# A message-passing network on one core: b2 added in place in PSUM, slot rows laid side by side in three regions, and the first stretch of targets with its ten sorted units first

## The chip, the cores and the metric

One core of one Trainium2 chip runs the whole program. The metric is the device time of one execution in microseconds (us); less is better. Engines are called as in the profile: PE (TensorE matmul), PEld (its weight load), DVE (VectorE), ACT (ScalarE), POOL (GpSimd), SP (SyncE, which here only issues DMAs).

## What is computed

A graph of 5000 nodes with 128 features and 165000 edges sorted by target goes through six layers, then a residual and a layer norm:

```
for l in range(6):
    W   = ssp(edge_attr @ mlp_w1[l] + mlp_b1[l]) @ mlp_w2[l] + mlp_b2[l]     # ssp(x) = softplus(x) - log 2
    W   = W * C[:, None]                                                    # cutoff by edge length
    xf  = h @ conv_w1[l]
    msg = xf[src] * W
    agg = segment_sum(msg, dst, 5000)
    h   = h + (ssp(agg @ conv_w2[l] + conv_b2[l]) @ lin_w[l] + lin_b[l])
out = layernorm(x + h)
```

## The kernel before

**Units.** The edges are cut into 323 units of 512 (four tiles of 128). They are taken in 14 windows of 23 units. In each window the first 10 units are re-sorted by source block (a block is 125 nodes, 40 blocks): block b gets one tile of 128 slots, so ten "sorted" units of four tiles, and what does not fit goes to one "spill" unit of three tiles. The 13 other units of a window, and one behind the last window, stay as they are ("near"). `steps` (L87 to L97) is the order in which a layer goes through them, 337 units: in each window near and sorted ones alternate, the spill unit stands in the middle of the near ones.

**Where xf[src] comes from.** For a sorted unit PE multiplies a one-hot (`pick`) with the three bf16 parts of xf that stay in SBUF (`pick_x`, L1469, 12 matmuls into the one bank `p_xg`). For a near or spill unit POOL issues an indirect DMA per tile that gathers rows of xf from HBM into one of 8 `xg` buffers (L787 to L798); these 197 units of a layer, 774 tiles, are called gathered here. POOL waits ahead of a layer's first gather until all rows of xf are stored (L786), and from the ninth gathered unit on until `msg_done` of the unit eight before (L789).

**Preparation, once, ahead of the layers.** `prep_order` (L515 to L549) is one list that every engine walks. For every window DVE ranks its edges (`rank` to `rank_slots`, L1010 to L1073); ACT and SP load attributes, PE turns them (`rec`, L1425), ACT puts records of 104 floats together (4 of meta: source within its block, relative target, cutoff, source; then 100 attributes), and POOL scatters them into `slot_rows` in HBM (L778). SP has filled a window's part of `slot_rows` with zeros before (`zero_slots`, L574 to L581). About a window later SP reads each slot unit back (`back`, L594 to L604, four rows of 416 B for each partition, 128 rows apart); PE turns it (`post`, L1434), ACT copies it, DVE makes the one-hots times cutoff (`hots`, L1136) and the pick one-hots, and SP stores all three in HBM. When all of it has landed, DVE sets a flag and all engines enter the layers.

**A layer** (`near()` of each engine, two layers in a loop turn). For each unit u PE runs `lin` of u+2 (edge_attr @ w1 into `p_lin`), `edge_w` of u (@ w2 into `p_w`, two banks by turns), `scatter` of u-1 (one-hot matmul into `p_near` or `p_win`), then `pick_x` of u. ACT makes abs, exp and log of u+2. DVE runs, in this order:

```
edge_ssp(m, p, u + 1)      # L1202
bias_w(m, p, u)            # L1193: w_edge (SBUF) = p_w (PSUM) + b2
message(m, p, u)           # L1217: msg = w_edge * xg, or w_edge * p_xg
if near(u - 1): add_near   # L1229: agg_t += p_near
```

At the end of a window `add_window` (L1238) adds `p_win` to the aggregate; this happens 84 times, 14 a layer, 24 units apart, and serves below as a clock of the layer. Ten node groups of 500 nodes (`node_part`, five parts each) are put in as soon as their targets are complete, at units 48, 72, 120, 144, 192, 216, 240, 288 and 312; the tenth runs behind the last unit, with nothing beside it. The next layer's first `pick_x` waits for the split parts of all ten groups (L1472). SP's loads stand in program order, each waiting until its buffer is free.

Of the kernel before, what the change touches and what calls it, by code (L numbers as in the profile page):

```python
# [12 lines left out]
P = 128  # L13
# [37 lines left out]
ZERO_PARTS = 4  # L51
SLOT_BUFS = 4
# [16 lines left out]
def gnn_resnorm(nc, edges, x_t, x_rows, src_idx, dst_idx, edge_len, attr_t, weights, b2_rows, out):  # L69
# [13 lines left out]
    assert src_blocks * TILE == SORTED * UNIT and SPILL == 1 and wins % 2 == 0  # L83
# [5 lines left out]
    for w in range(wins):  # L89
# [36 lines left out]
    def width(u):  # L126
        return tiles_at(u) * TILE
# [33 lines left out]
    slots = wins * slot_units * UNIT  # L161
    slot_rows = nc.dram_tensor("slot_rows", [slots, REC], F32, kind="Internal").ap()
# [5 lines left out]
    with ExitStack() as ctx:  # L168
# [46 lines left out]
        with ExitStack() as before:  # L215
# [23 lines left out]
            block_no = early("block_no", [P, wt])  # L239
            pairs = early("pairs", [P, wt, wt], BF16)  # L240
# [78 lines left out]
        slots_zeroed = [sem(f"slots_zeroed{i}") for i in range(2)]  # L319
# [196 lines left out]
        for n in range(max(-(-len(sort_units) * slot_units // SORTED) + 2 * SORTED, 96)):  # L516
            w, i = divmod(n, SORTED)
            if n < len(sort_units):
# [3 lines left out]
                if i == 2 and w + 1 < wins:  # L522
                    prep_order.append(("zero", w + 1))
# [30 lines left out]

        def picks_before(q):
            return q // slot_units * SORTED + min(q % slot_units, SORTED)

        @block.sync
        def _(sp):
# [14 lines left out]
            def zero_slots(w):  # L574
                rows = slot_rows[w * slot_units * UNIT:(w + 1) * slot_units * UNIT, :]
                if w >= 2:
                    sp.wait_ge(slots_zeroed[w % 2], 16 * ZERO_PARTS * (w // 2))
                for part in range(ZERO_PARTS):
                    some = slot_units * UNIT // ZERO_PARTS
                    sp.dma_start(rows[part * some:(part + 1) * some, :].rearrange("(p r) c -> p (r c)", p=P), zeros[:, :]  # L580
                                 ).then_inc(slots_zeroed[w % 2], 16)  # L581
# [3 lines left out]
            for what, n in prep_order:  # L585
# [8 lines left out]
                if what == "back":  # L594
# [4 lines left out]
                    if n >= BACK_BUFS:  # L599
                        sp.wait_ge(back_turned, n - BACK_BUFS + 1)  # L600
                        sp.wait_ge(hots_made, n - BACK_BUFS + 1)
                    sp.dma_start(back[n % BACK_BUFS][:, :, :],
                                 slot_rows[n * UNIT:(n + 1) * UNIT, :].rearrange("(t p) c -> p t c", p=P)
                                 ).then_inc(back_loaded[n % BACK_BUFS], 16)  # L604
                if what == "hots_store":
                    sp.wait_ge(hots_made, n + 1)
                    sp.dma_start(slot_hots[n], hots_new[n % HOTS_BUFS][:, :, :].rearrange("p t c -> p (t c)")
                                 ).then_inc(hots_out[n % HOTS_BUFS], 16)
                if what == "store":
                    w, i = slot_list[n]  # L610
                    sp.wait_ge(turned_copied, n + 1)
                    sp.dma_start(slot_attr[n], turned[n % TURNED_BUFS][META:REC, :]).then_inc(attr_out[n % TURNED_BUFS], 16)
# [142 lines left out]
        def _(pool):  # L755
# [61 lines left out]
        def _(act):  # L817
# [16 lines left out]
            for what, n in prep_order:  # L834
# [10 lines left out]
                if what == "post":  # L845
# [4 lines left out]
                    nc.scalar.copy(lo_row[n % TURNED_BUFS][:, :], p_back[n % 2][LO:LO + 1, :])  # L850
                    nc.scalar.copy(turned[n % TURNED_BUFS][0:REC, :], p_back[n % 2][0:REC, :]).then_inc(turned_copied, 1)
# [93 lines left out]
        def _(dve):  # L945
# [23 lines left out]
            real = halves * UNIT_TILES  # L969
            dve.wait_ge(dst_loaded, 16)  # L970
# [666 lines left out]
```

## Time and profile before

| | |
|---|---|
| median of 3 runs | 7259.71 us (7258.52 to 7260.85) |
| the profiled execution | 7271.28 us, span 7269.4 us |
| preparation (up to the first gather) | 0 to 1079 us |
| six layers | 1079 to about 7232 us |
| norm and output | to the end |
| PE busy, share of the span | 6367.2 us, 88% |
| DVE busy | 5102.8 us, 70% |
| POOL busy | 5157.6 us, 71% |
| ACT busy | 4347.5 us, 60% |

In the views, a line of a timeline is start, duration, engine, line of the kernel, operation, output<-inputs, count and, in brackets, the engine's idle time just before it and what released it. Issuing a DMA is not counted as busy, on POOL an indirect DMA is, since its descriptors are made there.

### The profile page before, as it was taken

How to read it: one execution, taken by the hardware profiler on the slowest of the kernel's cores; microseconds unless marked ns; L12 is line 12 of the kernel's file. 1: busy time of each engine (PE TensorE's matmuls, PEld its weight loads, DVE VectorE, ACT ScalarE, POOL GpSimd, SP SyncE). 2: the span in 40 equal slices, each digit the busy share in tenths (PEclk: the TensorE clock that was granted, in tenths of full speed). 3: DMA queues.
4: the chain of work that ended last, by engine and by line, in shares of the span. 5: the costliest groups of instructions: out<-in, count | busy, mean ns of one | idle time of the engine just before them, and what ended most of it. 6: DMA issues, size and time to landing. Idle time of an engine off the chain costs nothing. (4 is left out here: it accounts for less than half of the span.)

```text
span 7269.4 us, 212313 instructions
## 1 busy us (share of the span) xinstructions
PE 6367.2 (88%) x74697; PEld 4966.3 (68%) x74697; DVE 5102.8 (70%) x9045; ACT 4347.5 (60%) x7015; POOL 5157.6 (71%) x5220
## 2 busy tenths in 40 slices
PE   2433349999999999989999899999899999899997
PEld 1222227777777777777777677777677777677775
DVE  7665646777767777767777677777677777677776
ACT  1222226666666666656666666666566666566665
POOL 5555637777767777767777677777677777677774
PEclk7555559999999999999999999999999999999998
DMA  6888877777767777767777676777677776677765
GB/s 187 244 241 248 251 218 213 212 210 213 213 187 208 211 210 212 213 181 210 213 212 213 184 208 204 213 213 211 179 213 210 211 212 206 188 213 211 213 211 183
DMA packets 1062383, 1526.85 MB, mean 210 GB/s; under 512 B 253657, under 2 KB 617629, under 8 KB 1061013
## 3 DMA queue, kind: packets, MB, share of 16 engines
q1 hardware_dynamic: 844054, 1131.96, 50.2%
q0 software_dynamic: 166528, 334.50, 17.8%
q10 hardware_dynamic: 50750, 46.60, 2.1%
q8 instruction: 633, 10.37, 0.6%
q14 instruction: 418, 3.42, 0.1%
HBM read 1299.55 MB, written 215.52 MB: 208 GB/s over the span
## 5 line engine op out<-in xcount | busy, mean ns | idle before, releaser
L795 POOL DMA_INDIRECT xg<-xf_rows,src_all x4392 | 4308.5, 981 | 1553.6 <-issue 1383.0
L1466 PEld LDWEIGHTS p_w<-w_sb,ssp 128*128 128x128 f32 x16008 | 2117.2, 192 | 960.6 <-issue 840.5
L1457 PE MATMUL p_lin<-attr_sb,w_sb 101*128 101x512 f32 (+1 forms) x4048 | 2152.9, 613 | 72.7 <-DVE ssp L1202 27.9
L873 ACT ACTIVATE x_act<-p_lin 128x512 f32<-128x512 f32 (+1 forms) x2024 | 1197.4, 592 | 1668.7 <-PE p_lin L1457 1649.0
L1466 PE MATMUL p_w<-w_sb,ssp 128*128 128x128 f32 x16008 | 2125.5, 275 | 0.0
L1193 DVE TENSOR_TENSOR w_edge<-p_w,b_all 128x512 f32<-128x512 f32 (+1 forms) x2022 | 1379.3, 682 | 590.8 <-PE p_w L1466 519.3
L877 ACT ACTIVATE x_act<-x_act,half_col 128x512 f32<-128x512 f32 (+1 forms) x2024 | 1452.3, 718 | 71.1 <-issue 5.4
L1202 DVE SCALAR_TENSOR_TENSOR ssp<-p_lin,x_act 128x512 f32<-128x512 f32 (+1 forms) x2023 | 1375.2, 680 | 24.4 <-ACT x_act L877 14.8
L875 ACT ACTIVATE x_act<-x_act 128x512 f32<-128x512 f32 (+1 forms) x2024 | 1267.6, 626 | 64.1
L1502 PE MATMUL p_win<-slot_hot,msg 128*128 128x168 f32 x7224 | 1186.5, 307 | 8.9 <-DMA slot_hot<-slot_hots 4.9
L1502 PEld LDWEIGHTS p_win<-slot_hot,msg 128*128 128x128 f32 x7224 | 1049.3, 191 | 10.1 <-DMA slot_hot<-slot_hots 5.1
L1217 DVE TENSOR_TENSOR msg<-w_edge,xg 128x512 f32<-128x512 f32 (+1 forms) x1182 | 809.4, 685 | 266.6 <-DVE w_edge L1193 127.9
L778 POOL DMA_INDIRECT slot_rows<-rec,slot_no x560 | 586.7, 1048 | 409.3 <-ACT rec L843 250.4
L1217 DVE TENSOR_TENSOR msg<-w_edge,p_xg 128x512 f32<-128x512 f32 x840 | 577.4, 687 | 309.0 <-PE p_xg L1476 290.9
L1457 PEld LDWEIGHTS p_lin<-attr_sb,w_sb 101*128 101x128 f32 x4048 | 645.8, 192 | 166.5 <-issue 89.9
L1476 PE MATMUL p_xg<-xf_parts,pick 125*128 125x128 bf16 x10080 | 712.1, 221 | 3.3 <-DVE xf_parts L1268 3.0
L1476 PEld LDWEIGHTS p_xg<-xf_parts,pick 125*128 125x128 bf16 x10080 | 575.5, 98 | 39.5 <-issue 3.6
L1491 PE MATMUL p_near<-onehot,msg 128*32 128x32 f32 x35136 | 504.8, 199 | 69.4 <-DVE agg_t L1229 52.0
L1491 PEld LDWEIGHTS p_near<-onehot,msg 128*32 128x32 f32 x35136 | 385.7, 112 | 207.2 <-issue 58.7
L1229 DVE TENSOR_TENSOR agg_t<-p_near,agg_t 128x32 f32 x1098 | 210.9, 192 | 336.6 <-issue 330.0
L1143 DVE TENSOR_SCALAR hots_new<-node_no,back 128x168 f32<-128x168 f32 x616 | 193.3, 376 | 292.0 <-DMA back<-slot_rows 286.3
L1439 PE MATMUL p_xg<-ident,back 128*104 128x128 f32 x308 | 82.2, 423 | 308.8 <-DMA back<-slot_rows 308.8
(147 smaller groups left out, 2438.2 us busy)
## 6 DMA issues: line engine op xcount, KB each, us to landing
slot_hot<-slot_hots SPq DMA_DIRECT2D x844, 336.0 KB
attr_sb<-attr_t SPq DMA_DIRECT2D x1101, 200.0 KB
attr_sb<-slot_attr SPq DMA_DIRECT2D x843, 200.0 KB
pick<-slot_pick SPq DMA_DIRECT2D x844, 125.0 KB
onehot<-near_hot SPq DMA_DIRECT2D x1102, 64.0 KB
xg<-xf_rows,src_all POOLq DMA_INDIRECT x4392
slot_hots<-hots_new SPq DMA_DIRECT2D x154, 336.0 KB, 9.0
slot_rows<-zeros SPq DMA_DIRECT2D x56, 572.0 KB, 7.2
```

The costliest lines, as they stand in the source:

```text
L795: nc.gpsimd.indirect_dma_start(out=xg[g % XG_BUFS][:, t * P:(t + 1) * P], out_offset=None, in_=xf_rows[p], in_offset=bass.IndirectOffsetOn ...
L873: nc.scalar.activation(x, p_lin[s][:, 0:width(u)], ACT.Abs).then_inc(abs_done, 1)
L875: nc.scalar.activation(x, x, ACT.Exp, scale=-1.0).then_inc(exp_done, 1)
L877: nc.scalar.activation(x, x, ACT.Ln, bias=half_col[:, :], scale=0.5).then_inc(ln_done, 1)
L1193: nc.vector.tensor_tensor(w_edge[turn(p, u)][:, 0:width(u)].rearrange("p (t f) -> p t f", f=P), p_w[turn(p, u)][:, 0:width(u)].rearrange(" ...
L1202: nc.vector.scalar_tensor_tensor(out=ssp[s][:, 0:width(u)], in0=p_lin[s][:, 0:width(u)], scalar=0.0, in1=x_act[s][:, 0:width(u)], op0=ALU. ...
L1217: nc.vector.tensor_tensor(msg[turn(p, u)][:, cols], w_edge[turn(p, u)][:, cols], x[:, cols], ALU.mult).then_inc(msg_done, 1)
L1457: nc.tensor.matmul(p_lin[s][:, 0:width(u)], w1[w], attr_sb[j][0:lin_rows, 0:width(u)], start=True, stop=True).then_inc(lin_done, 1)
L1466: mm = nc.tensor.matmul(p_w[s][:, cols], ssp[s][:, cols], w2[p], start=True, stop=True)
L1476: mm = nc.tensor.matmul(p_xg[:, t * P:(t + 1) * P], pick[b % G_BUFS][0:BLOCK, t * TILE:(t + 1) * TILE], xf_parts[p][0:BLOCK, steps[u][2] * ...
L1491: mm = nc.tensor.matmul(p_near[f:f + STRIP, 0:NEAR], msg[s][:, t * TILE + f:t * TILE + f + STRIP], onehot[a % HOT_BUFS][:, t, :], start=(t ...
L1502: mm = nc.tensor.matmul(p_win[:, 0:SPAN], msg[s][:, t * TILE:(t + 1) * TILE], slot_hot[j][:, t, :], start=(u == first_of[w] and t == 0), s ...
```

## The change

1. **b2 in place.** For near and spill units DVE writes p_w + b2 back into the same PSUM bank, and the product reads it there; sorted units still go through `w_edge` in SBUF. `edge_w` now waits for `msg_done` of unit u-2 instead of `w_biased`.
2. **Slots.** `slot_rows` has three regions that the windows use by turns instead of one for each window. Only the three are zeroed, all during window 0 (12 DMAs instead of 56). From window 3 on POOL waits until the window three before has been read back; old records in unused slots are made harmless by a mask `held` on the cutoff. Slots within a unit are numbered so that the four (three) rows of a partition are adjacent: `back` reads one run for each partition. Spill units are stored and read with three tiles instead of four.
3. **Order.** In window 0 the ten sorted units come first, then the 13 near ones and the spill unit; `pick_x` waits only for the split of the node group that its unit reads.

```diff
+        if w == 0:
+            at = range(SORTED)
...
-    slots = wins * slot_units * UNIT
-    slot_rows = nc.dram_tensor("slot_rows", [slots, REC], F32, kind="Internal").ap()
+    slot_rows = nc.dram_tensor("slot_rows", [REGIONS * slot_units * UNIT, REC], F32, kind="Internal").ap()
...
-                if i == 2 and w + 1 < wins:
-                    prep_order.append(("zero", w + 1))
+                if w == 0 and i % 3 == 1 and i // 3 + 1 < REGIONS:
+                    prep_order.append(("zero", i // 3 + 1))
...
-                    sp.dma_start(back[n % BACK_BUFS][:, :, :],
-                                 slot_rows[n * UNIT:(n + 1) * UNIT, :].rearrange("(t p) c -> p t c", p=P)
+                    first = (w % REGIONS * slot_units + i) * UNIT
+                    sp.dma_start(back[n % BACK_BUFS][:, 0:tiles_in(i), :].rearrange("p t c -> p (t c)"),
+                                 slot_rows[first:first + tiles_in(i) * TILE, :].rearrange("(p t) c -> p (t c)", t=tiles_in(i))
...
-                    wait_alone(pool, "pool", slots_zeroed[w % 2], 16 * ZERO_PARTS * (w // 2 + 1))
+                    if w < REGIONS:
+                        wait_alone(pool, "pool", slots_zeroed[w], 16 * ZERO_PARTS)
+                    else:
+                        wait_alone(pool, "pool", back_turned, (w - REGIONS + 1) * slot_units)
+                        wait_alone(pool, "pool", hots_made, (w - REGIONS + 1) * slot_units)
...
+                stepped(nc.vector.tensor_reduce(four_no[:, :], at_least[:, :, UNIT_TILES:src_blocks:UNIT_TILES], AX.X, ALU.add))
+                stepped(nc.vector.tensor_scalar(held[:, w, 0:src_blocks], p_near[:, held_at], row_no[:, :], None, ALU.is_gt))
...
-                    out=slot_f[:, :], in0=block_no[:, :], scalar=float(TILE), in1=rank_of[:, :], op0=ALU.mult, op1=ALU.add))
+                    out=slot_f[:, :], in0=rank_of[:, :], scalar=float(UNIT_TILES), in1=block_no[:, :], op0=ALU.mult, op1=ALU.add))
+                stepped(nc.vector.scalar_tensor_tensor(
+                    out=slot_f[:, :], in0=four_no[:, :], scalar=float(UNIT - UNIT_TILES), in1=slot_f[:, :],
+                    op0=ALU.mult, op1=ALU.add))
+                stepped(nc.vector.tensor_scalar(held[:, w, src_blocks:], slot_at[:, :], p_near[:, src_blocks + 1:src_blocks + 2],
+                                                None, ALU.is_lt))
...
+                    nc.vector.tensor_tensor(c[:, 0:some], back[j][:, 0:some, CUT], held[:, w, at:at + some],
+                                            ALU.mult).then_inc(cut_masked, 1)
+                    dve.wait_ge(cut_masked, n + 1)
...
+            def weights_of(s, u):
+                return w_edge[s] if is_sorted(u) else p_w[s]
...
-                        w_edge[turn(p, u)][:, 0:width(u)].rearrange("p (t f) -> p t f", f=P),
-                        p_w[turn(p, u)][:, 0:width(u)].rearrange("p (t f) -> p t f", f=P),
+                        weights_of(s, u)[:, 0:width(u)].rearrange("p (t f) -> p t f", f=P),
+                        p_w[s][:, 0:width(u)].rearrange("p (t f) -> p t f", f=P),
                         b2_all[:, bass.ds(2 * m + p, 1), :].to_broadcast([P, tiles_at(u), P]), ALU.add).then_inc(w_biased, 1)
...
-                    nc.vector.tensor_tensor(msg[turn(p, u)][:, cols], w_edge[turn(p, u)][:, cols], x[:, cols], ALU.mult
+                    nc.vector.tensor_tensor(msg[s][:, 0:width(u)], weights_of(s, u)[:, 0:width(u)], x[:, 0:width(u)],
...
-                nc.tensor.matmul(p_near[:, 0:src_blocks], below[:, :], block_sum_b[:, :], start=True, stop=True
+                nc.tensor.matmul(p_near[:, 0:src_blocks], below[:, :], block_sum_b[:, :], start=True, stop=True)
+                nc.tensor.matmul(p_near[:, held_at], ones_b[:, :], block_sum_b[:, :], start=True, stop=True
...
-                    pe.wait_ge(w_biased, freed(m, p, u, 2))
+                    pe.wait_ge(msg_done, freed(m, p, u, 2))
...
-                    pe.wait_ge(xf_split, m * (2 * groups) + groups * (p + 1))
+                    pe.wait_ge(xf_split, m * (2 * groups) + (groups * p + steps[u][2] + 1))
```

## Rows read from the trace of the kernel before

**Rows 1.** The page: busy time, then the DMA engines' busy tenths in 40 slices.

```profile
PE 6367.2 (88%) x74697; PEld 4966.3 (68%) x74697; DVE 5102.8 (70%) x9045; ACT 4347.5 (60%) x7015; POOL 5157.6 (71%) x5220
...
DMA  6888877777767777767777676777677776677765
```

**Rows 2.** Lines L795 and L778: min/median/max ns, first and last start; POOL's first gather.

```profile
L795 POOL DMA_INDIRECT xg<-xf_rows,src_all x4392: 940/944/1461, 1079.3 to 7197.2; - x200
...
L778 POOL DMA_INDIRECT slot_rows<-rec,slot_no x560: 952/958/2496, 54.7 to 1003.3; - x187
...
1079.26 0.98 POOL L795 DMA_INDIRECT xg<-xf_rows,src_all  x1 [74.97 <-issue]
```

**Rows 3.** Groups by line: POOL's indirect DMAs in the layers and in the preparation.

```profile
L795 POOL DMA_INDIRECT xg<-xf_rows,src_all x4392 | 4308.5, 981 | 1553.6 <-issue 1383.0 <-DMA xf_rows<-xf_now 141.6 <-DVE msg L1217 29.0
...
L778 POOL DMA_INDIRECT slot_rows<-rec,slot_no x560 | 586.7, 1048 | 409.3 <-ACT rec L843 250.4 <-issue 158.9
L795 POOL DMA_INDIRECT xg<-xf_rows,spill_src x252 | 254.9, 1012 | 76.8 <-issue 76.8
```

**Rows 4.** Timelines of DVE, then of POOL, about 2257 and 2260 us.

```profile
2256.98 0.69 DVE L1217 TENSOR_TENSOR msg<-w_edge,xg 128x512 f32<-128x512 f32 x1 [0.19 <-DVE w_edge L1193]
...
2259.97 0.69 DVE L1217 TENSOR_TENSOR msg<-w_edge,p_xg 128x512 f32<-128x512 f32 x1 [0.23 <-PE p_xg L1476]
...
2257.21 1.28 POOL L795 DMA_INDIRECT xg<-xf_rows,src_all  x1 [0.30 <-issue]
...
2260.05 0.94 POOL L795 DMA_INDIRECT xg<-xf_rows,src_all  x1 [0.30 <-issue]
```

**Rows 5.** Two 24-unit stretches, with and without a node group: length, busy times, clock, DMA.

```profile
2746.90:2818.30 71.40, 70.99 (x874) 56.12 (x873) 53.36 (x92) 49.19 (x77) 54.72 (x55) 1.00 0.72 213
2890.20:2958.40 68.20, 68.15 (x863) 54.60 (x862) 49.89 (x87) 46.53 (x73) 52.35 (x53) 1.00 0.72 209
```

**Rows 6.** DVE timeline: adds of window 13, window 1 (next layer), and the very last.

```profile
2080.76 0.33 DVE L1238 TENSOR_TENSOR agg_t<-p_win,agg_t 128x168 f32 x1 [0.29 <-issue]
...
2248.50 0.33 DVE L1238 TENSOR_TENSOR agg_t<-p_win,agg_t 128x168 f32 x1 [0.29 <-issue]
...
7196.98 0.33 DVE L1238 TENSOR_TENSOR agg_t<-p_win,agg_t 128x168 f32 x1 [0.29 <-issue]
```

**Rows 7.** Timelines of the second layer's start: two products, POOL's first gather, PE's wait.

```profile
2103.88 0.69 DVE L1217 TENSOR_TENSOR msg<-w_edge,p_xg 128x512 f32<-128x512 f32 x1 [0.19 <-DVE w_edge L1193]
...
2111.87 0.76 DVE L1217 TENSOR_TENSOR msg<-w_edge,xg 128x512 f32<-128x512 f32 x1 [5.86 <-DMA xg<-xf_rows,src_all]
...
2105.67 0.94 POOL L795 DMA_INDIRECT xg<-xf_rows,src_all  x1 [30.16 <-DMA xf_rows<-xf_now]
```

**Rows 8.** DVE timeline: three products in a row of sorted, gathered, sorted units.

```profile
2166.82 0.69 DVE L1217 TENSOR_TENSOR msg<-w_edge,p_xg 128x512 f32<-128x512 f32 x1 [0.30 <-PE p_xg L1476]
...
2169.48 0.69 DVE L1217 TENSOR_TENSOR msg<-w_edge,xg 128x512 f32<-128x512 f32 x1
...
2172.69 0.69 DVE L1217 TENSOR_TENSOR msg<-w_edge,p_xg 128x512 f32<-128x512 f32 x1 [0.40 <-PE p_xg L1476]
```

**Rows 9.** The SP queue's packets, MB and share of 16 engines, 200:1000, then 1200:2000.

```profile
q1 hardware_dynamic: 138602, 146.97, 61.4%
...
q1 hardware_dynamic: 85782, 125.10, 49.8%
```

**Rows 10.** Preparation: the zeros' four DMAs of one window, and POOL's wait after.

```profile
604.34 6.61 SPq L580 DMA_DIRECT2D slot_rows<-zeros  x4
...
633.63 0.96 POOL L778 DMA_INDIRECT slot_rows<-rec,slot_no  x1 [15.59 <-ACT rec L843]
```

**Rows 11.** Read-back (KB, us to landing), a reduction's group, and the window 400:600.

```profile
back<-slot_rows SPq DMA_DIRECT2D x154, 208.0 KB, 9.3
...
L1020 DVE TENSOR_REDUCE block_sum_b<-pairs 128x40 bf16<-128x400 bf16 x14 | 13.3, 953 | 0.5
...
400.00:600.00 200.00, 75.50 (x281) 45.50 (x281) 120.66 (x248) 47.13 (x119) 111.87 (x108) 0.51 0.79 233
```

More of the change, by code:

```diff
@@ L51 @@
 ZERO_PARTS = 4
+REGIONS = 3
 SLOT_BUFS = 4
@@ L239, in gnn_resnorm @@
             block_no = early("block_no", [P, wt])
+            four_no = early("four_no", [P, wt])
+            slot_at = early("slot_at", [P, SPILL_TILES])
+            held = early("held", [P, wins, src_blocks + SPILL_TILES])
+            cut_held = [early(f"cut_held{j}", [P, UNIT_TILES]) for j in range(2)]
             pairs = early("pairs", [P, wt, wt], BF16)
@@ L318, in gnn_resnorm @@
         rel_ready = sem("rel_ready")
-        slots_zeroed = [sem(f"slots_zeroed{i}") for i in range(2)]
+        slots_zeroed = [sem(f"slots_zeroed{i}") for i in range(REGIONS)]
+        cut_masked = sem("cut_masked")
         rec_loaded = [sem(f"rec_loaded{j}") for j in range(LOAD_BUFS)]
@@ L969, in _ @@
             real = halves * UNIT_TILES
+            for t in range(SPILL_TILES):
+                stepped(nc.vector.tensor_scalar(slot_at[:, t:t + 1], row_no[:, :], float(SPILL_TILES), float(t), ALU.mult, ALU.add))
             dve.wait_ge(dst_loaded, 16)
@@ L1139, in _ @@
                     dve.wait_ge(back_loaded[j], 16 * (n // BACK_BUFS + 1))
+                    c = cut_held[n % 2]
+                    some, at = tiles_in(i), i * UNIT_TILES
+                    nc.vector.tensor_tensor(c[:, 0:some], back[j][:, 0:some, CUT], held[:, w, at:at + some],
+                                            ALU.mult).then_inc(cut_masked, 1)
                     if n >= HOTS_BUFS:
                         dve.wait_ge(hots_out[k], 16 * (n // HOTS_BUFS))
-                    for t in range(UNIT_TILES):
+                    dve.wait_ge(cut_masked, n + 1)
+                    for t in range(some):
                         last = nc.vector.tensor_scalar(hots_new[k][:, t, :], node_no[:, :], back[j][:, t, REL:REL + 1],
-                                                       back[j][:, t, CUT:CUT + 1], ALU.is_equal, ALU.mult)
+                                                       c[:, t:t + 1], ALU.is_equal, ALU.mult)
                     if i >= SORTED:
-                        last = nc.vector.tensor_copy(spill_src[:, w * SPILL + i - SORTED, :], back[j][:, :, SRC])
+                        last = nc.vector.tensor_copy(spill_src[:, w * SPILL + i - SORTED, 0:some], back[j][:, 0:some, SRC])
                     last.then_inc(hots_made, 1)
@@ L1184, in _ @@
                     dve.wait_ge(stored_j, 16 * len(those[j::len(stored)]))
-            for j in range(2):
-                dve.wait_ge(slots_zeroed[j], 16 * ZERO_PARTS * (wins // 2))
+            for zeroed in slots_zeroed:
+                dve.wait_ge(zeroed, 16 * ZERO_PARTS)
             nc.vector.tensor_reduce(far_flag[:, :], far_parts[:, :], AX.X, ALU.max).then_inc(flag_ready, 1)
+            def weights_of(s, u):
+                return w_edge[s] if is_sorted(u) else p_w[s]
             def near():
@@ L1437, in _ @@
                     pe.wait_ge(back_loaded[n % BACK_BUFS], 16 * (n // BACK_BUFS + 1))
-                    for t in range(UNIT_TILES):
+                    for t in range(tiles_in(slot_list[n][1])):
                         mm = nc.tensor.transpose(p_back[n % 2][0:REC, t * TILE:(t + 1) * TILE], back[n % BACK_BUFS][:, t, :], ident[:, :])
```

24 lines of the change are left out of this document (13 added, 11 removed).

## The prediction, made blind

> **What bounds the kernel now.** The page comes first [rows 1]: PE is busy 88% of the span, and the DMA engines 0.8 in slices 2 to 5 and 0.7 behind them. So there are two stages: the preparation up to 1079 us, in which DMA is the fullest, and six layers, in which PE seems to bound. Then the line of the gathers [rows 2, 3], which corrects that. From the first to the last gather 6118.9 us pass (1079.3 to 7197.2, and 0.95 for the last). POOL's own account of it: 4308.5 + 254.9 = 4563.4 us busy, 1383.0 + 76.8 us of issue, less the 75.0 ahead of the first gather, 141.6 us in five waits for the rows of xf between layers, and 29.0 us in 95 waits for a free buffer. That sums to the 6118.9. POOL never has time to spare inside a layer: 774 tiles at (4563.4 + 1384.8) / 4644 = 1.281 us are 991 us, then 28.3 us until the next layer's rows are stored, and a layer takes (7196.98 - 2080.76) / 5 = 1023.2 us [rows 6]. PE is nearly as full: a 24-unit stretch takes 68.2 us without a node group, with PE busy in 68.15 of them, and 71.4 with one, with PE busy in 70.99, all at the full granted clock, 1.00 [rows 5]. POOL's 55 tiles of such a stretch take 55 x 1.281 = 70.5 us. Both run in step, with POOL ahead by one to three units.
>
> **b2 in place.** Half of the gathers take 0.944 us, but the mean is 0.981 and 1.012 [rows 2, 3]: 4563.4 - 4644 x 0.944 = 179.5 us are excess. One pair out of many shows what it goes with [rows 4]: the gather at 2257.21 took 1.28 us and began 0.23 us into a product whose inputs both lie in SBUF (w_edge, xg); the one at 2260.05 took 0.94 us and began 0.08 us into a product that reads p_xg from PSUM. The 568 gathers behind 1300 us longer than 1.0 us nearly all began inside an operation with two SBUF inputs; 511 of them began in the first 0.5 us of such a product, and of 3869 short ones 11 did. The change takes that second SBUF input from all 1182 gathered products of the six layers; sorted products have one already. The Trainium skill (SBUF — State Buffer, "Who interferes with whom") has two sentences on it. One says that a DVE instruction with two SBUF inputs contends with a GpSimd instruction that reads SBUF; by that the excess goes. The other infers that a tensor_tensor does not stall descriptor generation; by that the excess would stay, which is a rival below. The rows agree with the first.
>
> I take nearly all the excess as gone, so a tile costs 0.944 + 0.30 = 1.247 us: 774 take 965 us, 26 less a layer. How much of it counts is set by who is late next, and that is PE. From window 1 to window 13 a layer has three more windows without a node group and nine with one: 3 x 68.2 + 9 x 71.6 = 849 us if PE alone sets the pace (71.4 [rows 5] and 0.2 for variation). Now it is 1023.2 less the seam from window 13 to window 1 (2080.76 to 2248.50, 167.7), 855.5. So 6 us a layer, and I count 5. The waits themselves cost nothing new. `edge_w` of u waits for the product of u-2, but PE has already waited for it, since scatter of u-2 stands before edge_w of u in its order; behind it are queued scatter and pick_x, who gain and lose nothing. DVE keeps its order and its waits. A write of DVE to PSUM has no row; reads from PSUM cost the same as from SBUF (0.69 both ways [rows 4]). I take 0; bounds are -0.05 us, a tenth of the operation's share, and +0.69, a whole second operation. DVE is busy 53.36 of 71.4 us [rows 5], with some 0.3 of issue at each add, so up to 0.7 us for each of the 14 gathered units would still lie beside PE.
>
> **The order of window 0.** It looks as if it should fill the hole at a layer's start: the first gathered product waits 5.86 us [rows 7]. But POOL starts at the same event as before, 24.9 us behind the last window add (2105.67 - 2080.76), and through window 1 it has the same 106 tiles to issue whatever the order of units. 24.9 + 106 x 1.281 + about 5 us for landing, product and add give 165.7 us, against 167.7 measured: POOL sets the whole seam, and the 5.86 us are repaid nowhere when they go. With the change: 24.9 + 106 x 1.247 + 5 = 162.1. The other side must not be later. A pair sorted-gathered takes 2172.69 - 2166.82 = 5.87 us and 10 s + 14 g = 68.2, so s = 3.49 and g = 2.38 us on PE. Ten sorted first are 34.9 us. In the run of 14 gathered ones DVE is slower than PE: its three operations and add_near take 2.66 us with next to no idle [rows 8], so 37.2 us. From the first product, 23.1 us behind the add [rows 7]: 23.1 + 34.9 + 37.2 + 63.6 (a stretch of 22 units) = 158.8, below POOL's 162.1. So this costs nothing in layers 2 to 6, where POOL's issue covers it; the gain there is the 4 us of faster tiles. SP's queue is passed too: in the ten units it loads 200 + 125 + 336 KB for each 3.5 us, four slots ahead, 14 us for loads that land in some 9 us even in the preparation [rows 11]. In the first layer the cover is gone: POOL starts 10 us before PE and is never waited for, so DVE's 37.2 instead of 14 x 2.38 = 33.3 shows, +4 us, and I add 1 for the eight full buffers. The freed wait of pick_x is worth 0: its product is released by w_edge [rows 7], 0.19 us behind DVE's own chain.
>
> Layers together: 5 x (5 + 4) - 5 = 40 us less.
>
> **The slots.** In the preparation POOL's gap shows the knot: each window SP issues four zero DMAs that take 6.61 us, reads back queue behind them, PE stands in order before the next records, and POOL waits 15.59 us [rows 10]. To price the queue I solve for it from the queue's share of 16 engines x 800 us [rows 9]: 138602 a + 146.97 MB b = 7859 us and 85782 a + 125.10 MB b = 6374 us give a = 9.8 ns a packet and b = 44 us a MB. Removed: 44 of 56 zero DMAs, 25.8 MB and about 11000 packets, (1140 + 110) / 16 = 78 us; `back` with 128 runs instead of 512, 154 x 384 x 9.8 ns / 16 = 36 us; the spill units' fourth tile, 2.7 MB, 7 us. That is 121 us of DMA work, and the engines are about 0.83 busy there (8 tenths and more [rows 1]), so 146 us of time if they bound it. The two early regions now sit in window 0, where no read-back is queued behind them. Added on DVE: a reduction of 360 elements (0.95 us by the nearest, of 400 [rows 11]) and three small operations (0.2 each) a window, 22 us, and a mask of at most 0.25 us for each of 154 units, 38 us, in an engine that is busy 120.66 of 200 us there [rows 11]; the mask's wait holds up four one-hot operations and SP's store behind them by as much. One more matmul a window is nothing. The new wait of POOL for window w-3 cannot bind: its last unit is read back some seven units before. I count 11 us of these as showing: 135 us less. The bounds: at least SP's issue of the zeros alone, 44 x 6.61 / 4 = 73 us, less 20 for DVE, so 53; at most until POOL's scatters bound, 560 x (1.048 + 0.30) = 755 us where they now take 950 [rows 2, 3], so 195 us.
>
> **Sum.** -135 - 40 = -175 us against the profiled 7271.3 (span 7269.4, 1.9 around it); that execution lies 11.6 us above the median of 7259.7, so the median becomes 7085.
>
> **The rivals.**
> - *POOL keeps its long gathers* (the skill's second sentence; or the wait moves to another operation with an SBUF input). Then the layers give only what their order gives, nothing, and the 5 us of the first: 7260 - 135 + 5 = 7130. Against it stands the contrast within [rows 4].
> - *The preparation gives little*: DVE's steps or the landing of reads set its pace, not bytes. 60 us there and 40 in the layers: 7160. For it: reads land only after 9.3 us [rows 11] with three buffers; against it, the gap in [rows 10].
> - *The seam is won too*: the 5.9 us and some 3 of slow clock behind it, 5 x 9 more: 7040. It needs POOL's start to move, which nothing does.
> - *Slower: DVE becomes the bound.* The in-place write to PSUM, and the read behind it, may cost more than 0.7 us a gathered unit. From that point each further 0.1 us costs 14 x 14 x 6 x 0.1 = 118 us; at 0.9 us the layers lose 236 + 20 against 135 won, 7380. No row has a PSUM access of DVE at twice the price.
> - *Nothing happens*: the zeros and reads were hidden by the same DVE chain, and PE alone paces the layers: 7260.
>
> **How the numbers follow.** Forecast 0.55, long gathers stay 0.15, little preparation 0.17, seam won 0.08, slower 0.03, nothing 0.02. The predicted time is the forecast's. The range reaches from 7010 (preparation -180, layers -70) to 7170 (the case of little preparation inside), and leaves out the two last cases and both bounds' ends. A measurement of this kernel can tell about 0.2% from no change, 15 us. Faster by more than that holds the first four cases, 0.95; same 0.02; slower 0.03.
>
> **What would show it.** Gathers: median 0.944 and mean below 0.955, and no long ones beside products. First gather near 945 us instead of 1079. Window 1 of a layer still some 162 us behind window 13 although the first product's wait is gone, and other waits for xg at the end of the run of 14. Stretches of 68 and 71.5 us with no stall later. SP's `back` issues shorter, and no 15 us gap of POOL in a window. I am wrong if the mean gather stays at 0.98, if the seam falls below 155 us, or if the preparation still ends behind 1020.

## The result and the profile after

| | before | after |
|---|---|---|
| median | 7260.28 us (4 runs, 7258.52 to 7262.55) | 7176.43 us (4 runs, 7172.57 to 7181.92) |
| profiled execution, span | 7269.4 us | 7176.1 us |
| first gather (the end of the preparation) | 1079.3 us | 1014.7 us |
| from there to the first layer's add of window 13 | 1001.5 us | 1006.9 us |
| one of the other five layers | 1023.2 us | 1016.7 us |
| in it: seam, window 13 to window 1 (mean of 5) | 169.3 us | 166.2 us |

The ratio is 0.9885, 95% interval [0.9868, 0.9902]: 84 us faster, where the forecast had 175 and its range began at 90. In the spans 93 us went: 64.6 ahead of the first gather, 28.7 behind it.

The page of the changed kernel, busy times and DMA tenths, to be held against [rows 1]:

```profile
PE 6370.1 (89%) x74697; PEld 4964.9 (69%) x74697; DVE 5144.4 (72%) x9244; ACT 4345.8 (61%) x7015; POOL 4999.0 (70%) x5220
...
DMA  6777777777767777667777667777677776677775
```

POOL has lost 159 us, DVE gained 42. Slices 2 to 5 went from 8 tenths to 7: the DMA engines have less to do in the preparation, and yet it shrank by only 6%.

The groups by line of the changed kernel, and its gathers by source (as [rows 2, 3]):

```profile
L808 POOL DMA_INDIRECT xg<-xf_rows,src_all x4392 | 4154.7, 946 | 1670.2 <-issue 1345.8 <-DMA xf_rows<-xf_now 231.2 <-DVE msg L1251 93.3
L791 POOL DMA_INDIRECT slot_rows<-rec,slot_no x560 | 596.9, 1066 | 336.0 <-ACT rec L856 176.5 <-issue 158.3 <-PE p_xg L1474 0.6
L808 POOL DMA_INDIRECT xg<-xf_rows,spill_src x252 | 239.9, 952 | 76.8 <-issue 75.3 <-DVE msg L1251 1.5
...
L808 POOL DMA_INDIRECT xg<-xf_rows,src_all x4392: 940/944/1458, 1014.7 to 7081.9; - x200
```

The mean gather fell from 0.981 to 0.946 us and a spill gather from 1.012 to 0.952, so 169 of the 179.5 us of excess are gone. POOL spends much of what it won on waiting: 231.2 us for xf instead of 141.6, 94.8 for a free buffer instead of 29.0. Its wait for records in the preparation fell by 74 us only, from 250.4 to 176.5.

DVE's groups in the layers. The first two lines are the operations in place, the other two those that sorted units kept:

```profile
L1227 DVE TENSOR_TENSOR p_w<-p_w,b_all 128x512 f32<-128x512 f32 (+1 forms) x1182 | 813.3, 688 | 281.9 <-PE p_w L1501 219.5
L1251 DVE TENSOR_TENSOR msg<-p_w,xg 128x512 f32<-128x512 f32 (+1 forms) x1182 | 806.6, 682 | 209.1 <-DVE p_w L1227 135.1
L1251 DVE TENSOR_TENSOR msg<-w_edge,p_xg 128x512 f32<-128x512 f32 x840 | 577.7, 688 | 354.1 <-PE p_xg L1511 328.4
L1227 DVE TENSOR_TENSOR w_edge<-p_w,b_all 128x512 f32<-128x512 f32 x840 | 576.4, 686 | 290.3 <-PE p_w L1501 289.5
```

The in-place means hold the 84 shorter operations of the spill units. At the full width of 128x512 an add that writes PSUM takes 697 ns (1098 of them) and one that writes SBUF 686 (840). That is 0.01 us a unit, where the forecast had 0 with bounds of -0.05 and +0.69, and the rival in which DVE becomes the bound has nothing under it.

### The profile page after: what moved, and what is told of

Read it like the earlier page. It is cut to its first block and busy times, and to the rows that moved or that the text cites. A ratio compares the mean times of both kernels' runs of the same rounds, so it can differ in the third digit from the quotient of the medians.

```text
span 7176.1 us, 212530 instructions
## 1 busy us (share of the span) xinstructions
PE 6370.1 (89%) x74697; PEld 4964.9 (69%) x74697; DVE 5144.4 (72%) x9244; ACT 4345.8 (61%) x7015; POOL 4999.0 (70%) x5220
## 5 line engine op out<-in xcount | busy, mean ns | idle before, releaser
L808 POOL DMA_INDIRECT xg<-xf_rows,src_all x4392 | 4154.7, 946 | 1670.2 <-issue 1345.8
L889 ACT ACTIVATE x_act<-x_act 128x512 f32<-128x512 f32 (+1 forms) x2024 | 1267.2, 626 | 64.6
L1227 DVE TENSOR_TENSOR p_w<-p_w,b_all 128x512 f32<-128x512 f32 (+1 forms) x1182 | 813.3, 688 | 281.9 <-PE p_w L1501 219.5
L1251 DVE TENSOR_TENSOR msg<-p_w,xg 128x512 f32<-128x512 f32 (+1 forms) x1182 | 806.6, 682 | 209.1 <-DVE p_w L1227 135.1
L791 POOL DMA_INDIRECT slot_rows<-rec,slot_no x560 | 596.9, 1066 | 336.0 <-ACT rec L856 176.5
L1227 DVE TENSOR_TENSOR w_edge<-p_w,b_all 128x512 f32<-128x512 f32 x840 | 576.4, 686 | 290.3 <-PE p_w L1501 289.5
L1492 PEld LDWEIGHTS p_lin<-attr_sb,w_sb 101*128 101x128 f32 x4048 | 642.9, 191 | 169.0 <-issue 94.8
```

The lines of the kernel that those rows point to most:

```text
L808: nc.gpsimd.indirect_dma_start(out=xg[g % XG_BUFS][:, t * P:(t + 1) * P], out_offset=None, in_=xf_rows[p], in_offset=bass.IndirectOffsetOn ...
L889: nc.scalar.activation(x, x, ACT.Exp, scale=-1.0).then_inc(exp_done, 1)
L1227: nc.vector.tensor_tensor(weights_of(s, u)[:, 0:width(u)].rearrange("p (t f) -> p t f", f=P), p_w[s][:, 0:width(u)].rearrange("p (t f) -> ...
L1251: nc.vector.tensor_tensor(msg[s][:, 0:width(u)], weights_of(s, u)[:, 0:width(u)], x[:, 0:width(u)], ALU.mult).then_inc(msg_done, 1)
L1492: nc.tensor.matmul(p_lin[s][:, 0:width(u)], w1[w], attr_sb[j][0:lin_rows, 0:width(u)], start=True, stop=True).then_inc(lin_done, 1)
```

## The experiments

Times are medians. Each kernel ran on one chip with the kernel before, which took 7268, 7264, 7259 and 7256 us in the four groups (7260 beside the changed kernel), and the ratio is against that one; a few us between kernels of different groups are no difference. The stages come from each profile, cut at the first gather and at the adds of windows 13 and 1. Traces with the same preparation put the first gather up to 9 us apart (1014.7, 1015.0 and 1007.8; 1079.3 and 1070.1), so less than that is not read from it.

| kernel | median, ratio with interval | first gather | first layer | layer | seams 1, 3, 5 | seams 2, 4 |
|---|---|---|---|---|---|---|
| before | 7260.3 | 1079.3 | 1001.5 | 1023.2 | 168.0 | 171.3 |
| after | 7176.4, 0.9885 [0.9868, 0.9902] | 1014.7 | 1006.9 | 1016.7 | 164.3 | 169.1 |
| e3 all regions zeroed | 7242.9, 0.9969 [0.9952, 0.9986] | 1075.2 | 1006.8 | 1015.9 | 164.6 | 165.5 |
| e4 old rows | 7170.5, 0.9860 [0.9843, 0.9877] | 1015.0 | 1006.6 | 1017.3 | 164.2 | 168.8 |
| e5 no mask | 7151.8, 0.9850 [0.9833, 0.9866] | 1003.7 | 1002.3 | 1014.0 | 163.9 | 163.3 |
| e6 attributes stored by ACT | 7142.7, 0.9841 [0.9824, 0.9858] | 986.6 | 1006.0 | 1015.6 | 164.6 | 164.5 |
| e9 half of the one-hots stored | 7101.8, 0.9780 [0.9764, 0.9797] | 938.4 | 1000.8 | 1015.0 | 163.5 | 167.4 |
| e2 b2 through SBUF | 7213.4, 0.9920 [0.9904, 0.9937] | 1015.0 | 1011.3 | 1025.1 | 168.6 | 175.1 |
| *old order:* e1 after with it | 7155.8, 0.9845 [0.9829, 0.9861] | 1007.8 | 1002.5 | 1014.6 | 163.1 | 163.8 |
| e8 before, with b2 in place alone | 7215.7, 0.9939 [0.9921, 0.9956] | 1070.1 | 998.0 | 1014.7 | 164.3 | 165.0 |
| e10 e1 and e6 together | 7131.4, 0.9828 [0.9814, 0.9843] | 981.1 | 1000.5 | 1014.2 | 163.2 | 164.3 |
| e11 e10 with old rows | 7116.3, 0.9807 [0.9793, 0.9820] | 964.6 | 1000.6 | 1013.4 | 163.5 | 163.6 |
| e12 e11 less two DVE steps | 7117.1, 0.9808 [0.9792, 0.9824] | 970.6 | 999.2 | 1013.3 | 163.1 | 164.8 |

### The order (e1)

```diff
-        if w == 0:
-            at = range(SORTED)
```

> The changed kernel with the old order of window 0 (near and sorted units by turns), all else as changed. My theory: POOL's issue of the gathers set the start of a layer, so the order was worth nothing in layers 2 to 6 and cost 5 us in the first: total 5 to 10 us less or equal to the changed kernel's 7176, and from window 13 to window 1 of the next layer 162 to 168 us as against 166.3 in the changed kernel. Rival (the seam is won by the order): this kernel is slower by 5 x 5 to 5 x 9 = 25 to 45 us, 7200 to 7220, with a first wait for xg of about 6 us in each layer.

The old order is 20.6 us faster, 10 us more than the theory allowed, and the rival, which had it slower, fell. (By the ratios it is 29 us; e10 against e6, the same edit once more, is 11.) The layers behind the first took 1014.6 instead of 1016.7, the first 1002.5 instead of 1006.9: 15 us, and the other 7 us of the trace lie within what the preparation varies by. Layers that an edit does not touch vary too (e5's take 1014.0 with the new order), so the price of the order is better read from all the kernels with b2 in PSUM. The six with the new order (after, e3, e4, e5, e6, e9) have layers of 1015.8 us and first layers of 1004.9 in the mean, the five with the old one (e1, e8, e10, e11, e12) 1014.0 and 1000.2. That is 1.7 us a layer and 4.7 in the first, 13 us in all. So the order costs time in every layer, and without it the layers would have given 9 us each, as forecast.

DVE's timeline of the changed kernel from the second layer's seam: the add of window 13, the first and the tenth sorted product, then the 12th to 14th gathered one, and the add of window 1.

```profile
2021.63 0.33 DVE L1272 TENSOR_TENSOR agg_t<-p_win,agg_t 128x168 f32 x1 [0.29 <-issue]
...
2044.24 0.69 DVE L1251 TENSOR_TENSOR msg<-w_edge,p_xg 128x512 f32<-128x512 f32 x1 [0.19 <-DVE w_edge L1227]
...
2076.34 0.69 DVE L1251 TENSOR_TENSOR msg<-w_edge,p_xg 128x512 f32<-128x512 f32 x1 [1.05 <-PE p_xg L1511]
...
2107.24 0.69 DVE L1251 TENSOR_TENSOR msg<-p_w,xg 128x512 f32<-128x512 f32 x1
...
2111.22 0.69 DVE L1251 TENSOR_TENSOR msg<-p_w,xg 128x512 f32<-128x512 f32 x1 [1.62 <-DMA xg<-xf_rows,src_all]
...
2117.17 0.69 DVE L1251 TENSOR_TENSOR msg<-p_w,xg 128x512 f32<-128x512 f32 x1 [3.60 <-DMA xg<-xf_rows,src_all]
...
2185.91 0.33 DVE L1272 TENSOR_TENSOR agg_t<-p_win,agg_t 128x168 f32 x1 [0.29 <-issue]
```

The same view of e1 (its lines are numbered two lower): the adds of windows 13 and 1, and the one long wait between them.

```profile
2010.30 0.33 DVE L1270 TENSOR_TENSOR agg_t<-p_win,agg_t 128x168 f32 x1 [0.29 <-issue]
...
2040.81 0.69 DVE L1249 TENSOR_TENSOR msg<-p_w,xg 128x512 f32<-128x512 f32 x1 [5.71 <-DMA xg<-xf_rows,src_all]
...
2172.51 0.33 DVE L1270 TENSOR_TENSOR agg_t<-p_win,agg_t 128x168 f32 x1 [0.29 <-issue]
```

The order does what it is for: ten sorted products from 2044.24, and the 5.86 us of [rows 7] are gone. POOL starts at its old place (2046.14, 24.5 us behind the add), and the 55 tiles of the window's gathered units have been issued at 24.5 + 55 x 1.247 = 93.1 us behind the add. The product that uses the last of them, the 14th gathered one, came at 95.5. From there PE has 23 units and the window's add still to go, and took 68.7 us, as long as a whole stretch (the forecast had 63.6 for it). 95.5 + 68.7 = 164.3. With the old order DVE waited longer for xg in this seam (9.3 us in six waits against 5.2 in two) and yet was through in 162.2, since POOL's and PE's work lay side by side to the end.

Every second seam is slower for another reason. DVE's timeline again, before and after, in the third layer's seam: the add of window 13, an operation that waits for the weights that SP loads anew once in two layers, and the first product.

```profile
3101.47 0.33 DVE L1238 TENSOR_TENSOR agg_t<-p_win,agg_t 128x168 f32 x1 [0.29 <-issue]
...
3130.96 0.15 DVE L1275 TENSOR_SCALAR cb2m<-w_sb 128x1 f32<-128x1 f32 x1 [4.19 <-DMA w_sb<-weights]
...
3132.66 0.69 DVE L1217 TENSOR_TENSOR msg<-w_edge,p_xg 128x512 f32<-128x512 f32 x1 [0.20 <-DVE w_edge L1193]
```

```profile
3037.66 0.33 DVE L1272 TENSOR_TENSOR agg_t<-p_win,agg_t 128x168 f32 x1 [0.29 <-issue]
...
3064.05 0.15 DVE L1309 TENSOR_SCALAR cb2m<-w_sb 128x1 f32<-128x1 f32 x1 [4.14 <-DMA w_sb<-weights]
...
3069.01 0.69 DVE L1251 TENSOR_TENSOR msg<-w_edge,p_xg 128x512 f32<-128x512 f32 x1 [0.20 <-DVE w_edge L1227]
...
3206.85 0.33 DVE L1272 TENSOR_TENSOR agg_t<-p_win,agg_t 128x168 f32 x1 [0.29 <-issue]
```

Here the first product comes 31.2 us (before) and 31.4 us (after) behind the add, not 23.1. From it PE's work takes as long as ever, and this seam comes to 169.2 us. e1's first product in this seam came at 29.4, with 162.8 for the seam: with the interleaved order most of such a delay lies in POOL's shadow. The other kernels bear it out. With the new order a first product at 26.6 and 26.8 us (e5) went with seams of 162.7 and 164.0, one at 29.5 and 29.7 (e6) with 164.6 and 164.4, one at 31.5 (e4, both) with 168.8 and 168.7. Why the start of these seams differs by 5 us between kernels whose layers are alike is open; the wait for the weights itself is 3.6 to 4.3 us in all of them. Over all eleven, the new order costs 0.8 us in an odd seam (164.2 against 163.4) and 2.1 in an even one (166.4 against 164.3).

### b2 (e2, e8)

e2 is the changed kernel with the sum in `w_edge` for all units, e8 the kernel before with the new place alone:

```diff
             def weights_of(s, u):
-                return w_edge[s] if is_sorted(u) else p_w[s]
+                return w_edge[s]
```

> The changed kernel with b2 added into w_edge in SBUF for all units. My theory: the gathers go back to a mean of 0.98 us and POOL paces the layers again, 5 to 7 us a layer longer, 7205 to 7215, the preparation unchanged at 1015. Rival (the in-place write only swaps buffers, and the gathers are short for another reason): mean stays at 0.946 and the time at 7176.

> The kernel before with b2 in place in PSUM for gathered units and nothing else. Preparation stays at 1079; gathers fall to a mean of 0.946; a layer from 1023.2 to about 1014.6 (as in the changed kernel with the old order, whose layers took 1014.6), first layer unchanged: 5 x 8.6 = 43 us less than before, 7217 beside 7260. Rival (half of this came with the other parts): less than 25 us.

Both say the same, and both theories held in the median. Two points they missed: e2's layers lose more than 5 to 7 us, and the first layer has its part too. e2's layers take 8.4 us more and its first one 4.4; e8's take 8.5 less than before and its first one 3.5. The medians agree: e2 is 37 us above the changed kernel (46 in the layers of the traces), e8 49 below the kernel it ran beside. The groups of e2, and then of e8:

```profile
L808 POOL DMA_INDIRECT xg<-xf_rows,src_all x4392 | 4307.9, 981 | 1577.3 <-issue 1380.0 <-DMA xf_rows<-xf_now 138.1 <-DVE msg L1251 59.1
```

```profile
L795 POOL DMA_INDIRECT xg<-xf_rows,src_all x4392 | 4154.8, 946 | 1652.4 <-issue 1342.0 <-DMA xf_rows<-xf_now 231.8 <-DVE msg L1219 78.6
```

The mean follows the place of the sum and nothing else. e2's timelines of DVE and POOL show the pair once more, a gather that began 0.22 us into a product with two SBUF inputs, and the one after it:

```profile
3000.91 0.69 DVE L1251 TENSOR_TENSOR msg<-w_edge,xg 128x512 f32<-128x512 f32 x1 [0.19 <-DVE w_edge L1227]
```

```profile
3001.13 1.30 POOL L808 DMA_INDIRECT xg<-xf_rows,src_all  x1 [0.30 <-issue]
3002.73 0.94 POOL L808 DMA_INDIRECT xg<-xf_rows,src_all  x1 [0.30 <-issue]
```

### The slots (e3, e4, e5)

e3 gives every window its own region again and zeroes all 14, each a window ahead; e4 puts the slots of a partition back 128 rows apart; e5 leaves the mask out.

```diff
-                if w == 0 and i % 3 == 1 and i // 3 + 1 < REGIONS:
-                    prep_order.append(("zero", i // 3 + 1))
+                if i == 2 and w + 1 < wins:
+                    prep_order.append(("zero", w + 1))
```

```diff
-                                 slot_rows[first:first + tiles_in(i) * TILE, :].rearrange("(p t) c -> p (t c)", t=tiles_in(i))
+                                 slot_rows[first:first + tiles_in(i) * TILE, :].rearrange("(t p) c -> p t c", p=P)
```

```diff
-                    nc.vector.tensor_tensor(c[:, 0:some], back[j][:, 0:some, CUT], held[:, w, at:at + some],
-                                            ALU.mult).then_inc(cut_masked, 1)
-                    dve.wait_ge(cut_masked, n + 1)
```

> The changed kernel with slot_rows of 14 windows, each zeroed in its own window as before, adjacent rows and mask kept. My queue model priced the zeros at 78 us of work, 94 of time: preparation ends at 1015 + 94 = 1109. Rival A (SP's issue time of the zeros only): 1015 + 44 x 1.65 = 1088. Rival B (the zeros are mostly absorbed, another chain paces the preparation): under 1050. If rows and mask cost as much as they give, it lands near before's 1079.

> The changed kernel with the old numbering of slots in HBM (rows of a partition 128 apart, so read-back in 512 pieces of 416 B), three regions kept. My queue model: 154 x 384 pieces x 9.8 ns / 16 = 36 us of work, 40 to 45 of time, preparation ends at 1055 to 1060. Rival (the issue of a read-back still takes 1.72 us in the changed kernel, so pieces were never its price): 1015 to 1025, no difference.

> The changed kernel without the mask operation per slot unit and without the two operations that make `held` (it leaves out that unused slots count for nothing). The three regions saved 60 us and adjacent rows 0, so the preparation should be 1015 but for what DVE's additions cost. Theory 1 (DVE's chain is late: read-back landed, mask, one-hots, store): ends 20 to 40 us earlier, 975 to 995. Rival (the pace is the landing of SP's DMAs, DVE's additions lie beside it): 1010 to 1017.

The zeros are worth 60.5 us (1075.2 less 1014.7; 66 in the medians), less than the 94 of the theory and the 73 of its first rival. The adjacent rows are worth nothing (1015.0), as e4's rival said. The mask costs 11 (1003.7), between e5's theory and its rival and little more than the traces vary by. e5's median lies 25 us below the changed kernel's; the other 14 are in its layers, which have no mask in them, above all in the even seams of the section before, and count as chance. The queue's own account says that the engines did get less work from the adjacent rows. SP's queue in 200:900 us (packets, MB, share of 16 engines), for the changed kernel and then for e4:

```profile
q1 hardware_dynamic: 79971, 114.79, 54.3%
```

```profile
q1 hardware_dynamic: 123996, 115.00, 56.9%
```

At the same bytes, 44025 packets fewer save 2.6% of 16 x 700 us, 291 us or 6.6 ns a packet (the forecast had solved 9.8 from two stretches with different work in them). That is 18 us for each engine in the window, and none of it shows in the time. The Trainium skill (DMA: Bandwidth & Descriptors, "Specifications") wants at least 512 B in a transfer for the full rate. The runs of 416 B do cost more engine time here, which agrees with it in direction; what they don't cost is time of this stage, which moves 231 GB/s.

### What the preparation goes by (e6, e9)

e6 moves the stores of the turned attributes from SP's queue to ACT, still one for each unit:

```diff
-                    sp.wait_ge(turned_copied, n + 1)
-                    sp.dma_start(slot_attr[n, :, 0:tiles_in(i) * TILE], turned[n % TURNED_BUFS][META:REC, 0:tiles_in(i) * TILE]).then_inc(attr_out[n % TURNED_BUFS], 16)
...
+                    act.wait_ge(turned_copied, n + 1)
+                    act.dma_start(slot_attr[n, :, cols], turned[n % TURNED_BUFS][META:REC, cols]).then_inc(attr_out[n % TURNED_BUFS], 16)
```

e9 stores half of each unit's one-hots; the layers load that half twice, so it leaves out part of what sorted and spill units add to the aggregate:

```diff
-                    sp.dma_start(slot_hots[n, :, 0:some * SPAN], hots_new[n % HOTS_BUFS][:, 0:some, :].rearrange("p t c -> p (t c)")
+                    sp.dma_start(slot_hots[n, :, 0:some * SPAN // 2], hots_new[n % HOTS_BUFS][:, 0:some, :].rearrange("p t c -> p (t c)")[:, 0:some * SPAN // 2]
```

> The changed kernel with the stores of slot_attr issued by ACT right behind its copy instead of by SP an iteration or two later. ACT waits 593 us in the preparation for such a store to land, 141 times. Theory 2 (the ring of three turned buffers sets the pace through late stores): preparation ends 40 to 100 us earlier, 915 to 975. Rival (bytes on the DMA engines set it): within 10 us of 1015, and ACT waits as long for something else.

> The changed kernel storing only the first half of each unit's one-hots (168 instead of 336 KB for 154 units, 26 MB less, about as much as the zeros' 25.8 MB; the layers then read the first half twice, so the scatter of sorted and spill units is left incomplete). If bytes set the preparation's pace as with the zeros: 50 to 60 us less, 955 to 965. Rival (the zeros cost by standing as a burst ahead of the read-back, not by their bytes): under 20 us, 995 or later.

Bytes do count: e9 stores 154 x 168 KB = 26 MB less, and the first gather comes 76 us sooner, 2.9 us a MB, more than its theory said. (Its median is 75 us lower in all, while the trace has another 16 us behind the first gather, so the stage may have gained as little as 59, 2.3 a MB.) The zeros' 25.8 MB gave 60 us, 2.3 a MB. Who issues them counts too: e6 moves the same bytes and is ready 28 us sooner, less than the 40 to 100 of its theory and more than its rival's 10. ACT's groups show one thing that it changed. First the changed kernel's rows, then e6's, for ACT's first copy out of PSUM for a unit, ahead of which it waits for a free buffer:

```profile
L864 ACT CAST lo_row<-p_win 1x512 bf16<-1x512 f32 (+1 forms) x77 | 43.5, 565 | 294.4 <-DMA slot_attr<-turned 289.6 <-PE p_win L1474 4.7
L864 ACT CAST lo_row<-p_xg 1x512 bf16<-1x512 f32 (+1 forms) x77 | 43.5, 565 | 309.4 <-DMA slot_attr<-turned 303.8 <-PE p_xg L1474 3.6 <-PE p_lin L1481 1.9
```

```profile
L862 ACT CAST lo_row<-p_xg 1x512 bf16<-1x512 f32 (+1 forms) x77 | 43.4, 563 | 193.1 <-PE p_xg L1474 190.9 <-issue 2.2
L862 ACT CAST lo_row<-p_win 1x512 bf16<-1x512 f32 (+1 forms) x77 | 43.3, 563 | 172.8 <-PE p_win L1474 172.8
```

593 us of waiting for a store of SP's turned into 364 us of waiting for PE, which waits for the read-back.

SP's own waits in 200:900 us are for DVE and PE, hardly for ACT. First two lines of the changed kernel, then one of e6 (waited for; us in total, times, longest):

```profile
SPq L616 <- DVE hots_new L1172: 54.9, 38, 5.1
...
SPq L621 <- ACT turned L865: 12.9, 15, 1.5
```

```profile
SPq L616 <- DVE hots_new L1172: 167.8, 79, 6.5
```

Stores that wait for ACT hold SP up for 12.9 us of 700 only. What fills SP is the issuing itself. Added up from its timeline, SP's DMA instructions last 662 us of these 700 in the kernel before, 623 in e3 (63 of them for zeros), 597 in the changed kernel, 598 in e4, 534 in e9 and 435 in e6, where SP waits for DVE instead. The stores that e6 took away had lasted 108 us there, so it changed two things at once: ACT's buffers come free sooner (PE's waits for ACT's copies fell from 78 to 13 us in that window), and SP issues less. No run parts the two, nor the bytes of the zeros from the time that their issue takes.

### Together (e10, e11, e12)

e10 is the changed kernel with the edits of e1 and e6, e11 with that of e4 too, and e12 lacks the reduction and the small operation that only the adjacent rows need:

```diff
-                stepped(nc.vector.tensor_reduce(four_no[:, :], at_least[:, :, UNIT_TILES:src_blocks:UNIT_TILES], AX.X, ALU.add))
...
-                stepped(nc.vector.scalar_tensor_tensor(
-                    out=slot_f[:, :], in0=four_no[:, :], scalar=float(UNIT - UNIT_TILES), in1=slot_f[:, :],
-                    op0=ALU.mult, op1=ALU.add))
```

> The changed kernel with two edits: the old order in window 0, and ACT instead of SP issuing the stores of the turned attributes (one for each tile). Theory: the two work in different stages, so their savings add. Order undone alone gave 7155.8 against 7176.4 (20.6 less, all behind the first gather), the stores from ACT alone 7142.7 (33.7 less, of which 28 ahead of the first gather). Sum: 7122, first gather at 980 to 990 us, 1014.6 us a layer, seams of 162 to 165. Rival: part of what the stores on ACT gave lay in the layers, as chance between executions; then the sum is near 7155.8 - 28 = 7128. Second rival: they overlap, and it stays at 7140 or above.

> The same kernel, with the old numbering of slots as well, so that the read-back takes four runs of 416 B for each partition, 128 rows apart, instead of one of 1664 B. In the changed kernel that made no difference (first gather at 1015.0 against 1014.7). Theory: pieces cost nothing here, whatever holds the queue up: 7122 again, first gather within 8 us of that of the kernel it is compared with. Rival: the pieces were hidden behind SP's waits for the turned attributes, and show once those are gone: the first gather comes up to 44 us later (the price of the forecast), 10 us or more in any case.

> The kernel with old order, stores from ACT and old rows, less the two small DVE operations a window that only the adjacent rows need (a reduction of 360 elements, 0.53 us, and one of 0.2 us): 14 x (0.73 + two steps of issue, some 0.3 each) = 19 us of DVE's time in the preparation, where DVE is busy 526 of 700 us. Theory: the preparation goes by the DMA queue, and what DVE loses counts only in part, as the mask did (38 us priced, 11 measured): 4 to 8 us less than 7116. Rival: nothing, within 4 us. Second rival: DVE's chain sets the pace once SP's queue is free, and all 19 us go: 7097.

e10 has the stages as expected (981.1, 1014.2, seams of 163 to 165), and a median 9 us above the sum of the two savings, near its first rival. e11 is a miss for both its theories: with four times as many pieces it is 15 us faster than e10 on the same chip, and the first gather 16.5 us sooner. SP's queue in 200:900 of e10, then of e11:

```profile
q1 hardware_dynamic: 69550, 94.61, 42.7%
```

```profile
q1 hardware_dynamic: 117949, 96.88, 46.5%
```

The engines are busier and the stage is shorter. Read-backs of e11 land 9.6 us after their issue, those of e10 after 10.3. Why the form with one run of 1664 B a partition is the slower one is open. The edit also changes where POOL's scatter puts the records in HBM, and no run parts the two. e12 is e11 again (7117.1 and 7116.3), as its first rival said: those two DVE steps cost nothing that shows. e11 is the best version found, 1.9% below the kernel before (143 us on the same chip), where the change as it stands gives 1.15%.

## Why the prediction was wrong

- **b2 in place: right in mechanism and in size.** 179.5 us of excess priced, 169 gone; 9 us a layer forecast, 8.5 in e8, 8.4 in e2 and 8.6 in e1. (Of e8's, 3.8 lie between the seams and 4.7 in them, where the forecast had 5 and 4.) Its rival, that a tensor_tensor leaves descriptor generation alone, fell with e2 and e8. The rule of the Trainium skill on two SBUF inputs (SBUF — State Buffer, "Who interferes with whom") agrees with these runs, and its inference beside it doesn't.
- **The order: "this costs nothing in layers 2 to 6, where POOL's issue covers it" failed twice.** It set POOL's whole seam (162.1) against PE's whole seam (158.8) and took the larger. With the sorted units first the two stand in series: 55 tiles of POOL, then a full stretch of PE, 24.5 + 68.6 + 2.4 + 68.7 = 164. The last term, 63.6 in the forecast, took 68.7. And the 23.1 us to the first product came from one seam [rows 7]; two of the five had 31.2 and 32.3 in the trace of before, and by the same sum 158.8 becomes 167. The first layer's +5 was right for the order (4.7). Against that stands b2's part in the first layer, 3.5 to 4.4, which the forecast had at nothing; the two should have left about +1, and the traces show +5.4, the rest within what the first layers with the new order vary by (1000.8 to 1006.9). The order costs 13 us in all, where the forecast had 5.
- **The preparation: 135 us were forecast, 65 came.** This holds most of the miss. Of its terms, the zeros (78 us of work, taken as 94 of time) gave 60. The adjacent rows (36, taken as 44) gave 0, and -15 in e11. The DVE additions that were counted as 11 cost 11, by e5 all in the mask and the two operations that make it. These make 49 of the 65; the other 15 (the spill units' fourth tile, priced at 8, and whatever the traces vary by) no run parts. The step that failed is "121 us of DMA work, and the engines are about 0.83 busy there, so 146 us of time if they bound it". They don't bind it alone: 18 us of work for each engine went with the adjacent rows, and no time with it. What sets the pace is shown in part only. SP's DMA instructions last 597 of the 700 us in 200:900, ACT waits for its stores to land and PE for its read-backs, and e6, which takes a store out of SP's hands, gained 28 us at the same bytes. Bytes do shorten it, at 2.3 to 2.9 us a MB, near the forecast's 44 us of engine time a MB over 16 engines, 2.75. Pieces don't. The lower bound of 53 us, from SP's issue of the zeros, was the end that came close. Whether SP's issuing, the landing of its transfers or both set the pace stays open.
- **The rival "the preparation gives little"** had the size (60 us, 7160) with a reason that is only half right: PE does wait for the reads to land, but bytes count too (e9), and DVE's steps hardly do (e12: 0). The mark for being wrong was close: the preparation ended at 1014.7 with 1020 named. Of the signs for being right, the waits for xg did come at the end of the run of 14, and POOL's longest wait for a record in 200:900 fell from 15.6 to 7.5 us. The read-back's issues did not get shorter: 1.86 us each in that window against 1.79 before and 1.60 in e4.

The sum as the runs would have it: -60 for the zeros, 0 for the rows, +11 for the mask, -8 for the spill tile (priced, not measured), 5 x -8.5 and -4 for b2, and +13 for the order: -90, with 84 measured in the medians and 93 in the traces.

## What to carry to other kernels

Work taken off a resource that is 80% busy is time only if no chain of waits runs through it; undo one part of such a change at a time before its price per piece and per byte is trusted. Where an order is changed so that the units of one engine come first and those of another after, add their times in series, and take the start from every instance of the place, not from one: what recurs every second time (a loop turn that loads weights) is in the trace. Look at how full the issuing engine is, and not only the DMA engines: SP spent 597 of 700 us on issuing, and a second engine for one kind of its transfers gave 34 us of 7176.

## What the runs showed of the hardware

- An indirect DMA of POOL that begins inside a DVE product with two SBUF inputs is held until about 1.5 us behind the product's start. In the trace of before, behind 1300 us, those that began 50 to 100 ns into one took 1.44 us in the median, those at 200 to 250 ns 1.28, those at 450 to 500 ns 1.03. The 34 that began in its first 40 ns took 0.94 like the rest. With one input in PSUM it doesn't happen: in the changed kernel none of the 36 gathers over 1.0 us in that part began in a product.
- A DVE add that reads and writes the same PSUM bank costs nearly what one into SBUF costs (697 and 686 ns at 128x512).
- A read-back of 208 KB in 512 runs of 416 B instead of 128 of 1664 B cost the engines 6.6 ns for each further packet and no time (1015.0 and 1014.7 us), and with a freer queue it was the faster form (964.6 and 981.1 us for the stage).
- The Trainium skill (DMA: Bandwidth & Descriptors, "Issuing engines are not separate DMA queues") says that a second issuing engine saves only issue time, usually little. Issue time was not little here: the stores that e6 moved had lasted 108 of 700 us on SP, and the preparation ended 28 us sooner with the same bytes. Whether the issue time or ACT's earlier buffers gave it, no run tells.
